# A gated cross-attention and mixture block: the end of the attention stage, written out engine by engine

## What was changed

The attention pipeline's loop ends after step 14, and steps 15 to 18 are written out for each engine, in a new order. In the loop two small operations leave VectorE: the constant columns of the keys are copied by GpSimd, and the router's logits stay in PSUM for all batches, with the bias added once for batches 0 to 11 and once for 12 to 15. The gate computation is cut into five functions placed apart; the float16 split of the gates goes to GpSimd. The first up product stands ahead of the last two token transposes. Of part 1, only the maxima and the shift stay ahead of the expert stage; the marks and sums follow experts 0 and 2. Three experts' weights instead of four are split ahead of the expert stage. VectorE no longer waits for the last residual before it.

```diff
-EARLY_EXPERTS = 4
+EARLY_EXPERTS = 3
...
+        p_route = bank[7][:, S:S + B * E].rearrange("p (b e) -> p b e", e=E)
 
...
                 step(b, b // 2, b % 2, lambda k: 0 <= b + k < B)
-            for b in range(B + 3):
+            for b in range(B - 1):
                 peeled(b)
...
+            def keys_constant(b, par):
+
+                pool.wait_ge(kqT_done, b - 1)
+                nc.gpsimd.tensor_copy(kst[par][:, :, 3 * DH:4 * DH],
+                                      kx[:, bass.ds(b, 1), :].to_broadcast([S, H, DH])).then_inc(kx_set, 1)
...
                 if exists(2):
                     query_lo(b + 2, par)
+                    keys_constant(b + 2, par)
...
-                if at_step(b, B + 1):
-                    for e in range(EARLY_EXPERTS // 2):
-                        expert_lo(e)
-                if at_step(b, B + 2):
-                    for e in range(EARLY_EXPERTS // 2, EARLY_EXPERTS):
-                        expert_lo(e)
-
...
+            def split_gates(part):
+
+                r = PARTS[part]
+                pool.wait_ge(gate_ready, part + 1)
+                nc.gpsimd.tensor_copy(gst[:, r, 0:E], gate[:, r, :]).then_inc(ghi_ready, 1)
+                pool.wait_ge(ghi_ready, part + 1)
+                nc.gpsimd.tensor_tensor(gst[:, r, E:2 * E], gate[:, r, :], gst[:, r, 0:E], ALU.subtract).then_inc(gst_ready, 1)
+
+            norms(B - 3, 1)
+            rescaling(B - 3, 1)
+            tokens_lo(B - 4, 0)
+            norms(B - 2, 0)
+            tokens_lo(B - 3, 1)
+            expert_lo(0)
+            rescaling(B - 2, 0)
+            norms(B - 1, 1)
+            rescaling(B - 1, 1)
+            tokens_lo(B - 2, 0)
+            split_gates(0)
+            expert_lo(1)
+            tokens_lo(B - 1, 1)
+            expert_lo(2)
 
...
                     if first and e + EARLY_EXPERTS < E:
                         expert_lo(e + EARLY_EXPERTS)
+                    if first and e == LAST_GATES - 2:
+                        split_gates(1)
...
-                if at_step(b, B):
-                    exponentials(0)
-                if at_step(b, B + 1):
-                    act.wait_ge(w1_in, 16)
-                    act.wait_ge(w2_in, 16)
-                    for e in range(EARLY_EXPERTS // 2):
-                        expert_hi(e)
-                if at_step(b, B + 2):
-                    gate_rows_out(0)
-                    for e in range(EARLY_EXPERTS // 2, EARLY_EXPERTS):
-                        expert_hi(e)
...
+            weights(B - 1, 1, 0)
+            values(B - 1, 1)
+            weights(B - 1, 1, 1)
+            tokens(B - 4, 0)
+            weights(B - 1, 1, 2)
+            weights(B - 1, 1, 3)
+            evacuate_pv(B - 2)
+            act.wait_ge(w1_in, 16)
+            act.wait_ge(w2_in, 16)
+            tokens(B - 3, 1)
+            residual(B - 3, 1)
+            exponentials(0)
+            expert_hi(0)
+            evacuate_pv(B - 1)
+            expert_hi(1)
+            tokens(B - 2, 0)
+            residual(B - 2, 0)
+            tokens(B - 1, 1)
+            expert_hi(2)
             exponentials(1)
+            residual(B - 1, 1)
+            gate_rows_out(0)
...
-                nc.vector.tensor_copy(kst[par][:, :, 3 * DH:4 * DH], kx[:, bass.ds(b, 1), :].to_broadcast([S, H, DH]))
+                if early(b, 2):
+                    nc.vector.tensor_copy(kst[par][:, :, 3 * DH:4 * DH], kx[:, bass.ds(b, 1), :].to_broadcast([S, H, DH]))
...
 
-            def route(b):
-                dve.wait_ge(route_done, b + 1)
-                nc.vector.tensor_tensor(lg[:, bass.ds(b, 1), 0:E].rearrange("p o e -> p (o e)"), p_route, bgs[:, :],
+            def gate_logits(part):
+
+                r = PARTS[part]
+                count = r.stop - r.start
+                dve.wait_ge(route_done, r.stop)
+                nc.vector.tensor_tensor(lg[:, r, 0:E], p_route[:, r, :], bgs[:, :].unsqueeze(1).to_broadcast([S, count, E]),
                                         ALU.add).then_inc(lg_ready, 1)
 
...
-                link(last)
-                nc.vector.tensor_tensor(below[:, r, :], lg[:, r, 0:E], top8[:, r, 0:1].to_broadcast(shape),
+                last.then_inc(top_ready, 1)
+
+            def shifted_gates(part):
+                r = PARTS[part]
+                dve.wait_ge(top_ready, part + 1)
+                nc.vector.tensor_tensor(below[:, r, :], lg[:, r, 0:E], top8[:, r, 0:1].to_broadcast([S, r.stop - r.start, E]),
                                         ALU.subtract).then_inc(below_ready, 1)
-                link(nc.vector.tensor_copy(top4[:, r, 0:TOP], top8[:, r, 0:TOP]))
-                for b in batches:
+                nc.vector.tensor_copy(top4[:, r, 0:TOP], top8[:, r, 0:TOP]).then_inc(top4_ready, 1)
+
+            def marked_gates(part):
+                dve.wait_ge(top4_ready, part + 1)
+                for b in range(B)[PARTS[part]]:
                     last = nc.vector.match_replace(marked[:, b, :], top4[:, b, :], lg[:, b, :], BIG)
-                link(last)
+                last.then_inc(marked_ready, 1)
...
+            def summed_gates(part):
+                r = PARTS[part]
+                dve.wait_ge(marked_ready, part + 1)
+                dve.wait_ge(expo_ready, part + 1)
+                nc.vector.scalar_tensor_tensor(chosen[:, r, :], marked[:, r, 0:E], BIG / 2, expo[:, r, :],
+                                               ALU.is_ge, ALU.mult).then_inc(chosen_ready, 1)
+                dve.wait_ge(chosen_ready, part + 1)
+                nc.vector.tensor_reduce(gsum[:, r], chosen[:, r, :], AX_X, ALU.add).then_inc(gsum_ready, 1)
 
             def softmax_gates(part):
                 r = PARTS[part]
-                shape = [S, r.stop - r.start, E]
-                dve.wait_ge(expo_ready, part + 1)
-                link(nc.vector.scalar_tensor_tensor(chosen[:, r, :], marked[:, r, 0:E], BIG / 2, expo[:, r, :],
-                                                    ALU.is_ge, ALU.mult))
-                link(nc.vector.tensor_reduce(gsum[:, r], chosen[:, r, :], AX_X, ALU.add))
-                link(nc.vector.reciprocal(grec[:, r], gsum[:, r]))
-                link(nc.vector.tensor_tensor(gate[:, r, :], chosen[:, r, :], grec[:, r].unsqueeze(2).to_broadcast(shape), ALU.mult))
-                link(nc.vector.tensor_copy(gst[:, r, 0:E], gate[:, r, :]))
-                nc.vector.tensor_tensor(gst[:, r, E:2 * E], gate[:, r, :], gst[:, r, 0:E], ALU.subtract).then_inc(gst_ready, 1)
+                dve.wait_ge(gsum_ready, part + 1)
+                nc.vector.reciprocal(grec[:, r], gsum[:, r]).then_inc(grec_ready, 1)
+                dve.wait_ge(grec_ready, part + 1)
+                nc.vector.tensor_tensor(gate[:, r, :], chosen[:, r, :],
+                                        grec[:, r].unsqueeze(2).to_broadcast([S, r.stop - r.start, E]), ALU.mult).then_inc(gate_ready, 1)
...
-                if at_step(b, B):
-                    largest_gates(0)
...
-                if at_step(b, B + 1):
-                    softmax_gates(0)
...
-                if exists(-3):
-                    route(b - 3)
+                if at_step(b, B - 2):
+                    gate_logits(0)
...
-                if at_step(b, B + 1):
-                    for e in range(EARLY_EXPERTS // 2):
-                        expert_lo(e)
-                if at_step(b, B + 2):
-                    for m in range(2):
-                        evacuate_gates(m)
...
+            largest_gates(0)
+            token_norm(B - 3, 1)
+            shifted_gates(0)
+            batch_out(B - 2, 0)
+            marked_gates(0)
+            token_norm(B - 2, 0)
+            batch_out(B - 1, 1)
+            summed_gates(0)
+            token_norm(B - 1, 1)
+            softmax_gates(0)
+            expert_lo(0)
+            evacuate_gates(0)
+            gate_logits(1)
             largest_gates(1)
-            for e in range(EARLY_EXPERTS // 2, EARLY_EXPERTS):
-                expert_lo(e)
-            softmax_gates(1)
-
+            shifted_gates(1)
+            expert_lo(1)
+            evacuate_gates(1)
+            expert_lo(2)
...
+                if early(n, 1):
+                    dve.wait_ge(res_ready, B)
...
@@ -926,10 +994,14 @@
                         finish(n - 1)
                     if first and e + EARLY_EXPERTS < E:
                         expert_lo(e + EARLY_EXPERTS)
+                    if first and e == 0:
+                        marked_gates(1)
+                    if first and e == 2:
+                        summed_gates(1)
+                        softmax_gates(1)
                     if first and e == LAST_GATES + 1:
                         evacuate_gates(2)
 
-            dve.wait_ge(res_ready, B)
             run_groups(dve, group, finish)
 
 
...
                 pe.wait_ge(k_ready, b + 1)
                 pe.wait_ge(q_ready, b + 1)
...
+                if b == EARLY_BATCHES:
+                    pe.wait_ge(lg_ready, 1)
```

(87 more changed lines are left out.)

## The program it belongs to

```python
# x (16, 128, 128), ctx (16, 128, 256); 16 heads of width 8; 16 experts of width 128, top 4
def _L0_xattn_ref(memory, query, b, seq_len):
    k_mem, v_mem = jnp.split(memory, 2, axis=2)
    Q = _split_heads(query, NUM_HEADS) * dh ** (-0.5)
    logits = jnp.einsum('bhqd,bhkd->bhqk', Q, Kh) + b
    logits = logits + MASK_VALUE * (1.0 - valid)[:, None, None, :]
    weights = jax.nn.softmax(logits, axis=-1)
    out = jnp.einsum('bhqk,bhkd->bhqd', weights, Vh)
def _L0_ffn_ref(x, norm_scale, wg, bg, w1, b1, w2, b2):
    xn = xf * jax.lax.rsqrt(jnp.mean(xf * xf, axis=-1, keepdims=True) + EPS) * norm_scale
    logits = xn @ wg + bg
    vals, idx = jax.lax.top_k(logits, K)
    gates = jax.nn.softmax(vals, axis=-1)
    h = jnp.einsum('th,ehd->etd', xn, w1) + b1[:, None, :]
    a = jnp.minimum(h[..., ::2], LIMIT)
    b = jnp.clip(h[..., 1::2], -LIMIT, LIMIT)
    s = a * jax.nn.sigmoid(ALPHA * a) * (b + 1.0)
    y = jnp.einsum('eti,eih->eth', s, w2) + b2[:, None, :]
    t = jnp.einsum('eth,te->th', y, gate_full)
x = x + jnp.tanh(g_xattn[0]) * _L0_xattn_ref(ctx_2048, _layernorm(x, axis=-1), L0_xattn_b, itok_Bx1_68_817)
x = x + jnp.tanh(g_ffn[0]) * _L0_ffn_ref(_layernorm(x, axis=-1), ...)
```

## Where the time went without the edit

| | before |
|---|---|
| median (3 runs) | 282.46 us, 281.72 to 284.5 |
| the profiled execution's own time | 282.91 us |
| its span | 281.1 us |
| busy: PE, DVE, ACT, POOL | 238.6, 233.4, 206.7, 136.0 us |
| 125 to 135 us: PE, DVE, ACT, POOL busy | 4.69, 8.27, 4.22, 4.29 us of 10 |
| 140 to 170 us: PE, DVE, ACT, POOL busy | 27.18, 29.42, 25.89, 19.67 us of 30 |
| granted TensorE clock, 115 to 135 us; 140 to 200 us | 0.50; 1.00 of full |

### Profiler output for the unedited kernel

The page is one execution under the profiler, slowest core; times in us unless marked ns, Lnnn a source line. Parts: engine busy times, 40 slices in busy tenths (PEclk is TensorE's granted clock), DMA queues, the critical chain, the costliest instruction groups (busy, mean ns, idle before and its releaser), DMA issues.

```text
span 281.1 us, 5755 instructions
## 1 busy us (share of the span) xinstructions
PE 238.6 (85%) x1925; PEld 128.6 (46%) x1925; DVE 233.4 (83%) x632; ACT 206.7 (74%) x417; POOL 136.0 (48%) x188
## 2 busy tenths in 40 slices
PE   0558889998987989784869998999999999999982
PEld 0335556665655656452424433344444444444430
DVE  5867888888889888748699999988988798988981
ACT  3547777778787777553888886888888879878870
POOL 2941333334343333234437777554565564655561
PEclk9999999997577575655699999999999999999998
DMA  3547900000000000000029644453555554643201
GB/s 70 167 144 214 305 10 2 1 3 2 0 2 3 0 3 2 0 3 0 6 71 142 97 101 123 145 129 115 154 140 131 132 145 140 147 133 109 79 0 37
DMA packets 19021, 22.58 MB, mean 80 GB/s; under 512 B 2816, under 2 KB 11312, under 8 KB 18992
## 3 DMA queue, kind: packets, MB, share of 16 engines
q1 hardware_dynamic: 18416, 22.21, 30.4%
q10 hardware_dynamic: 576, 0.01, 0.1%
HBM read 21.03 MB, written 1.18 MB: 79 GB/s over the span
## 4 chain that ended last, share of the span: by engine, by line
PE 56%; DVE 27%; issue 6%; POOL 5%; ACT 2%; DMA 1%; POOLq 0%; SPq 0%; DVEq 0%; ACTq 0%
PE bank L1084 10%; PE bank L1086 10%; PE bank L1085 10%; PE bank L994 8%; PE bank L958 5%; PE bank L947 4%; DVE bank L903 3%; DVE bank L679 3%; PE bank L968 3%; DVE q2T L727 2%; PE bank L1003 2%; POOL hidl L424 2%; DVE x1s L706 2%; DVE bank L698 2%; DVE gated L908 2%
## 5 line engine op out<-in xcount | busy, mean ns | idle before, releaser
L424 POOL TENSOR_TENSOR hidl<-hid,hidh 128x512 f16<-128x512 f32 x64 | 73.3, 1158 | 54.6 <-ACT hidh L571 54.6
L469 ACT ACTIVATE prob<-bank 128x512 f32<-128x512 f32 x64 | 37.9, 593 | 20.0 <-PE bank L979 19.3
L1084 PE MATMUL bank<-xh,w1h 128*128 128x512 f16 x128 | 49.0, 383 | 2.4 <-DVE hid L923 2.0
L571 ACT ACTIVATE hidh<-hid 128x512 f16<-128x512 f32 x64 | 40.1, 626 | 13.9 <-DVE hid L923 13.6
L1085 PE MATMUL bank<-xh,w1l 128*128 128x512 f16 x128 | 48.8, 382 | 0.0
L1086 PE MATMUL bank<-xl,w1h 128*128 128x512 f16 x128 | 48.8, 381 | 0.0
L679 DVE TENSOR_REDUCE bank<-bank 128x4 f32<-128x512 f32 x64 | 43.9, 691 | 4.7 <-PE bank L958 4.7
L604 ACT ACTIVATE bank<-bank,b1a 128x512 f32<-128x512 f32 x56 | 36.6, 654 | 8.3 <-PE bank L1086 7.9
L913 DVE SCALAR_TENSOR_TENSOR gated<-bank,call 128x512 f32<-128x512 f32 x56 | 38.1, 681 | 1.4 <-ACT bank L604 1.4
L903 DVE TENSOR_SCALAR bank<-bank,b1b 128x512 f32<-128x512 f32 x46 | 34.5, 749 | 0.0
L923 DVE SCALAR_TENSOR_TENSOR hid<-bank,gated 128x512 f32<-128x512 f32 x46 | 31.8, 691 | 1.6
(11 more groups left out here) (134 smaller groups left out, 443.5 us busy)
## 6 DMA issues: line engine op xcount, KB each, us to landing
call<-gates_dram SPq DMA_DIRECT2D x56, 256.0 KB, 3.3
call<-in_ctx_dram SPq DMA_DIRECT2D x16, 128.0 KB, 2.3
w1f<-in_L_ffn_w_dram SPq DMA_DIRECT2D x1, 2048.0 KB, 10.4
xall<-in_x_dram SPq DMA_DIRECT2D x16, 64.0 KB, 2.1
out_dram<-outb SPq DMA_DIRECT2D x4, 256.0 KB, 3.5
gates_dram<-gate_rows SPq DMA_DIRECT2D x16, 8.0 KB, 1.4
b2r<-in_L_ffn_b_dram SPq DMA_DIRECT2D x2, 8.0 KB, 3.0
len_i<-in_itok_Bx_dram ACTq DMA_DIRECT2D x1, 8.0 KB, 3.1
```

What stands on the lines that cost most here:

```text
L424: nc.gpsimd.tensor_tensor(hidl[e % HID_SLOTS][:, :], hid[k % RING][:, :], hidh[e % HID_SLOTS][:, :], ALU.subtract).then_inc(hidl_ready, 1)
L469: nc.scalar.activation(prob[par][:, i, :, :].rearrange("p j s -> p (j s)"), p_exp[i % 2][:, :], ACT.Exp).then_inc(prob_ready, 1)
L571: nc.scalar.activation(hidh[e % HID_SLOTS][:, :], hid[k % RING][:, :], ACT.Copy).then_inc(hidh_ready, 1)
L1084: nc.tensor.matmul(dst, wh, ah, start=start, stop=False)
```

## On the chip

New time over old: 1.0148, so slower.

The changed kernel takes 287.39 us (median of 4 runs, 285.46 to 288.16) against 282.78 us before, measured beside it. The ratio is 1.0148, with a 95% interval of 1.0086 to 1.0209: slower, by 0.9% to 2.1%. In a second comparison it took 287.0 us against 282.84 us, ratio 1.0102 (1.005 to 1.0154). The profiled execution took 285.46 us, its span is 283.4 us; the profiled execution of before took 282.91 us with a span of 281.1 us.

What follows compares the result with a forecast made beforehand. A chain mostly over VectorE, not the amount of work, was taken to bound the kernel between the stages. About 4 us at the start, less 1.7 us, plus 1.7 us from the loop gives 4.0 us, to 278.4 us (275.2 to 281.6).

Steps and rivals of the forecast that it cites:

- That the hand-written end brings the start about 4 us forward: Between attention and expert stage: VectorE begins the experts 4 to 5 us earlier, held to about 4 us by ScalarE.
- That the first group pays back 1.7 us: Expert stage's first group: last gates' marks and sums plus one more low half add about 1.7 us on full VectorE.
- That the loop gives 1.7 us: Attention loop: key constants and bias addition leave VectorE in some 13 steps; 2.9 us at stake, 1.7 us taken.
- The way to the other side: Rival: GpSimd feeds products late, loop gives nothing, first group loses its gain; about 283.5 us; slower by over 1%: 0.06.

Runs made afterwards that it cites:

- The loop's part alone: Kernel before with key constants on GpSimd, all logits kept in PSUM, bias added twice, token transposes not waiting for it; 281.47 us against 282.84 us, ratio 0.994.
- both parts put back: Changed kernel with four experts' weights split and the last four batches' gate work ahead of the expert stage; 282.9 us, ratio 0.9998 to the kernel before.

## Looking back

### Why the prediction was wrong: the end gained nothing, and the stage behind it paid back twice the forecast

The forecast was 278.4 us, 4.0 us faster; the kernel takes 287.39 us, 4.6 us slower by the medians. The main cause is the work that the change pushed behind the start of the expert stage. Take the stretch from the first silu to VectorE's 21st `hid` product (there is one such product for each expert and group of four batches, 64 in all): it is 49.5 us long instead of 45.9. With four experts' weights split ahead again and the last gates' marks, sums and split ahead again, everything else as changed, that stretch is 46.0 us and the time 282.9 us, ratio to the kernel before 0.9998 (0.9968 to 1.0028).

The forecast was a sum: 4.0 us from the written-out end of the attention stage, less 1.7 us paid back in the first group, and 1.7 us from the loop. In the first pair of traces the same three terms are 0.01 us for the end (from VectorE's last copy for the attention logits to the first silu), 3.65 us paid back (from there to the 21st product) and 1.37 us for the loop; together the last product comes 2.27 us later. Two steps failed, the start and the payback. The traced execution of the changed kernel is the fastest of its four (285.46 to 288.16 us). In a second trace, of 287.68 us, the loop ended 2.26 us later and the other two stretches were the same to 0.11 us.

- **That the hand-written end brings the start about 4 us forward.** This step failed. VectorE's first clip did come 3.0 us earlier (138.72 against 141.75 us) and its first `hid` product 2.31 us. But the end took 22.62 us from the last copy for the logits to the first silu, against 22.63 us before, and 22.61 to 22.70 us in the variants of the changed kernel. What remains of the head start is the earlier end of the loop and the gates left for later. The maxima and marks did leave the chain, but other links now stand in it. The silu stood behind the last exponentials and the table load, as forecast, and the exponentials came only at 137.09 us, behind the logits of the last batch. Ahead of these stand ScalarE's weight split before the copy of batch 15's values (TensorE waited 1.56 us for that copy), the first up product (six matmuls, 2.5 us at a granted clock of 0.50) before the last two token transposes, and the split of the gates on GpSimd, for which TensorE waited 0.59 us. When ScalarE's copy was moved ahead, TensorE waited 0.83 us less for it, and the start didn't move, as the transposes still stood behind the up product. That the up product's place is what holds the start is read from this order; it was not moved back by itself.
- **That the first group pays back 1.7 us.** This step failed too, and it is what made the kernel slower. It counted VectorE's extra busy time alone. From the first silu to the 21st `hid` product 3.65 us were lost. Putting the gates back ahead shortened this stretch by 2.4 us, although it put their sums and products on VectorE into the beginning of the same stretch: the cost was where they stood. Their split on GpSimd comes behind the fifth expert's work, and TensorE waited 1.12 us for it; one product of gates took 1.14 us instead of 0.23 while GpSimd subtracted beside it. How the 2.4 us divide between these was not measured. Putting the fourth expert's split back brought 1.4 us. With three experts ahead each low half of the weights (the small part of their float16 split, made by GpSimd) is made one expert later, and four came too late: TensorE waited 0.84, 0.69, 0.36 and 0.36 us. The prediction counted the late split only as more work for VectorE (0.28 us an expert), and it is a matter of lead.
- **Why a wait of TensorE counts, in a group that VectorE bounds.** From the 21st product on every version is the same to 0.01 us (86.15 to 86.16 us to the last product), with TensorE full: 20.00 of 20 us busy in each of the windows from 200 to 260 us. Once TensorE sets the pace, what it idled away before is never made up.
- **That the loop gives 1.7 us.** The loop's part alone on the kernel before is 0.6% faster (281.47 against 282.84 us, ratio 0.994, 0.9907 to 0.9973), near what was forecast. But 0.4 us of it lies in the end of the stage. And the loop's own end moved by 2.4 us among traces of the same loop, with the speed of TensorE.
- **The way to the other side.** It named GpSimd feeding the products late and a loop that gives nothing, with 283.5 us. The first half happened, and the second did not; its price and its chance (0.06 for slower by over 1%) were far too low. The lead of the low halves could have been read from the trace before: the low half that GpSimd made behind the first expert's work was ready at 146.3 us. With a lead of four it is the fifth expert's; with a lead of three it would be the fourth's, and TensorE was already in the fourth expert's up product at 146.04 us. In the changed kernel, which began the products 2.3 us earlier, the first such wait came at the seventh expert.

What stays open: with both parts put back the kernel equals the one before, while the loop's part alone beats it by 0.6%. The written-out end costs 0.4 us against that kernel (22.61 against 22.24 us) and the stretch from there to the 21st product 0.14 us. The other 1 us is within the intervals of the two ratios, and no trace ties it to a cause other than TensorE's speed in the loop.

### What to carry to other kernels

Work moved off the critical chain is not paid for by its busy time on the receiving engine alone: ask what each receiving engine feeds, and how many stages of lead remain. Where the producer is just in time, a lead cut from four to three costs stalls: here four of them, 2.25 us of TensorE's waits, of which 1.4 us showed in the time of the stage. Before rewriting the end of a pipeline for one engine's sake, follow the second longest chain; if it is as long, shortening the first buys nothing, as with the 22.62 us here.

### What the runs showed of the hardware

- A VectorE product of two SBUF tensors (128x64, float32) took 0.22 to 0.23 us with GpSimd idle and 1.14, 1.14 and 1.15 us in three traces in which a 1.16 us GpSimd subtraction had begun 0.1 us before it. VectorE's other work beside the same kind of subtraction, with PSUM among its operands, kept its length: the `hid` products took 0.69 us everywhere. A smaller case stands in the kernel before: the operation that makes `w2l` from two SBUF tensors took 0.28 us at 143.73 us, with GpSimd idle, and 0.58 us at 145.91 us, beside a GpSimd subtraction of 0.67 us begun at 145.67 us. The Trainium skill, in the page GPSIMD Engine Reference (Specifications), says that GpSimd's SBUF interfaces are shared with VectorE, with contention for instructions with two SBUF inputs. These traces agree.
- The record of TensorE's granted clock and the matmuls' durations can differ: with a granted 1.00 from 46 to 106 us the weighted-value matmuls took 421 ns on average, with a granted 0.70 they took 354 ns. The record of the clock and the time of the kernel go together the wrong way, too: of 23 executions of the kernel before on one chip, the eight with a recorded mean clock of 0.85 to 0.868 took 281.65 to 282.23 us, the four with 0.941 to 0.954 took 284.18 to 284.44 us. The Trainium skill warns in TensorE: Matmul & The Clock Gate (Seeing it yourself) that the clock events in traces have been seen to be unreliable; by these rows the recorded clock is not a measure of TensorE's speed here either.
- The same code ran its attention loop to 116.75 us in one execution and to 119.01 us in another, with TensorE slower in the second. An effect under 1% on such a stage needs many runs or a stretch that is free of it.
